# The last layer's units put in order of their target quarter, with another split of PSUM and another order of each unit's steps

### What is the reference?

```python
def _mobius_add(x, y, c):
    x2, y2, xy = sum(x * x), sum(y * y), sum(x * y)        # over the features
    num = (1.0 + 2.0 * c * xy + c * y2) * x + (1.0 - c * x2) * y
    den = 1.0 + 2.0 * c * xy + c ** 2 * x2 * y2
    return num / jnp.maximum(den, MIN_NORM)

def _logmap(x, y, c):
    sub = _mobius_add(-x, y, c)
    sub_norm = jnp.maximum(norm(sub), MIN_NORM)
    lam_x = 2.0 / jnp.maximum(1.0 - c * x2, MIN_NORM)
    arg = jnp.clip(sqrt_c * sub_norm, 0.0, TANH_CLIP)
    return 2.0 / (sqrt_c * lam_x) * jnp.arctanh(arg) * sub / sub_norm

# layer 3
w = adj / jnp.maximum(adj.sum(axis=1, keepdims=True), 1e-08)
log_ij = _logmap(x[:, None, :], x[None, :, :], c)
agg = jnp.einsum('ij,ijc->ic', w, log_ij)
transformed = agg @ weight + bias
x = _layernorm(x + _expmap(0, transformed, c))
```

### Which lines change?

The units run target quarter by target quarter, so that direct sums need one bank (4) and four additions, not two banks and eight. The two halves of a transposed `g` go to two banks (6 and 5), not one after the other through bank 6. VectorE's product reads the distances from PSUM and no longer twice the copy in SBUF, so `push_apart`, which changes that bank, comes after the product. The orders of a period change: on ScalarE the logarithm of the product comes first, then the logarithm of the sum, the next unit's distances, and the two exponentials; on VectorE the next unit's product comes ahead of this unit's sum, and both mirror weights after it, one period earlier than before. The products with `w3` (`move_x`) and the last flips go through bank 6 at other periods.

```diff
-        ORDERS = ["OOODOODODOODIIOODOOD", "OOOODIDIOOODODOOOO", "OOOODIDIOOOOOOOO", "OOOODIDIOOOOOOOODD"]
+        ORDERS = [(1, "OOODOODODOODII"), (0, "DDIIDD"), (2, "OOOOOOOODIDIOOOODOOOOD"), (3, "OOOOOOOODIDIOOOOOOOOOOOOOOOODD")]
...
# TensorE
             def push_apart(u):
...
-                pe.wait_ge(raised, u.n + 1)
+                pe.wait_ge(prod_made, u.n + 1)
...
+            def turn_g(u):
+
+                pe.wait_ge(g_made, u.n + 1)
+                moves = sum(n <= u.n for n in MOVES_AT)
+                if moves:
+                    pe.wait_ge(moved_kept, moves)
+                for h in range(2):
+                    if u.offs:
+                        pe.wait_ge(mirror_weighted, 2 * u.offs - 1 + h)
...
+                    for c in range(GB):
+                        mm = nc.tensor.transpose(ps[:, 6 - h, c * P:(c + 1) * P],
+                                                 u.angle[:, (h * GB + c) * P:(h * GB + c + 1) * P], ident[:])
+                    mm.then_inc(g_turned, 1)
...
+            push_apart(units[0])
             for n in range(LAST_PERIOD):
-                if unit_at(n):
-                    push_apart(units[n])
                 if unit_at(n + 1):
                     distances(units[n + 1])
-                if n - 1 in MOVED_AT:
-                    move_x(MOVED_AT.index(n - 1), range(GB, CB))
-                if n == FLIP_AT[2]:
-                    turn_flips(2)
-                if turned_at(n - 2):
-                    turn_g(units[n - 2], 1)
                 if unit_at(n - 2):
                     gather(units[n - 2])
                 for quad, c in products[n]:
                     mirror_products(quad, c)
                 if turned_at(n - 1):
-                    turn_g(units[n - 1], 0)
-                if n in MOVED_AT:
-                    move_x(MOVED_AT.index(n), range(GB))
+                    turn_g(units[n - 1])
+                if unit_at(n + 1):
+                    push_apart(units[n + 1])
+                if n in MOVES_AT:
+                    move_x(MOVES_AT.index(n))
...
# ScalarE
             for n in range(LAST_PERIOD):
-                v = unit_at(n - 1)
-                if v:
-                    act.wait_ge(sum_made, v.n + 1)
-                    nc.scalar.activation(v.angle, v.angle, ACT.Ln, scale=2.0 / DIST_SCALE).then_inc(
-                        angle_made, 1)
-                u = unit_at(n)
+                u, v = unit_at(n), unit_at(n - 1)
                 if u:
                     act.wait_ge(prod_made, u.n + 1)
                     nc.scalar.activation(u.log, u.log, ACT.Ln, bias=TINY_PROD, scale=1.0).then_inc(log_made, 1)
+                if v:
+                    act.wait_ge(sum_made, v.n + 1)
+                    nc.scalar.activation(v.angle, v.angle, ACT.Ln, scale=2.0 / DIST_SCALE).then_inc(angle_made, 1)
+                if unit_at(n + 1):
+                    raise_dist(units[n + 1])
+                if u:
                     if u.n >= 3:
                         act.wait_ge(weighted, u.n - 2)
...
                     nc.scalar.activation(u.angle, u.log, ACT.Exp, scale=0.5).then_inc(root_made, 1)
                 if n == 0:
                     copy_nodes(2)
-                if unit_at(n + 1):
-                    raise_dist(units[n + 1])
...
# VectorE
                 dve.wait_ge(raised, u.n + 1)
-                V.scalar_tensor_tensor(u.log, u.log, DIST_SCALE, u.log, ALU.add, ALU.mult).then_inc(prod_made, 1)
+                V.scalar_tensor_tensor(u.log, ps[:, u.banks:u.banks + 2, :].rearrange("p h c -> p (h c)"),
+                                       0.5 * DIST_SCALE, u.log, ALU.add, ALU.mult).then_inc(prod_made, 1)
...
             multiply(units[0])
             for n in range(LAST_PERIOD):
-                v = unit_at(n - 3)
-                if v and v.last:
-                    add_direct(v)
-                if n - 1 in products_end[:-1]:
-                    quad = products_end.index(n - 1)
-                    add_mirror(quad, units[quad_ends[quad]])
                 v = unit_at(n - 1)
                 if v:
                     dve.wait_ge(angle_made, v.n + 1)
                     dve.wait_ge(inv_made, v.n + 1)
                     V.scalar_tensor_tensor(v.angle, v.angle, ANGLE_CLIP, v.log, ALU.min, ALU.mult).then_inc(g_made, 1)
-                if turned_at(n - 2):
-                    mirror_weights(units[n - 2], 0)
+                w = unit_at(n - 2)
+                if w and w.last:
+                    add_direct(w)
+                if n - 1 in products_end[:-1]:
+                    quad = products_end.index(n - 1)
+                    add_mirror(quad, units[quad_ends[quad]])
+                if unit_at(n + 1):
+                    multiply(units[n + 1])
...
-                if turned_at(n - 2):
-                    mirror_weights(units[n - 2], 1)
-                if unit_at(n + 1):
-                    multiply(units[n + 1])
+                if turned_at(n - 1):
+                    mirror_weights(v, 0)
+                    mirror_weights(v, 1)
```

More of the change, by code:

```diff
@@ L218, in adjacency_stack @@
         TURN_OF = SETS[0] + SETS[1]
-        ORDERS = ["OOODOODODOODIIOODOOD", "OOOODIDIOOODODOOOO", "OOOODIDIOOOOOOOO", "OOOODIDIOOOOOOOODD"]
-        UNITS = sum(len(order) for order in ORDERS)
+        ORDERS = [(1, "OOODOODODOODII"), (0, "DDIIDD"), (2, "OOOOOOOODIDIOOOODOOOOD"), (3, "OOOOOOOODIDIOOOOOOOOOOOOOOOODD")]
+        UNITS = sum(len(order) for I, order in ORDERS)
         class Unit:
@@ L248, in columns @@
                 return of.rearrange("p (t i c) -> p i t c", t=2, i=2)[:, self.targets[h]]
[L250 to L260, removed]
-                units.append(u)
[L262 to L272, removed]
+        units, turned_units = [], []
+        for I, order in ORDERS:
+            left = {"O": [(J, I, k) for J in range(I) for k in range(CB)], "I": [(I, I, k) for k in range(2)],
+                    "D": [(I, I, k) for k in range(GB)]}
+            assert all(order.count(kind) == len(left[kind]) for kind in left)
+            for i, kind in enumerate(order):
+                u = Unit(len(units), kind, *left[kind].pop(0))
+                u.first, u.last = i == 0, i == len(order) - 1
+                units.append(u)
         for u in units:
-            u.sums = 4 if u.off else 5
             u.row = u.n % EDGE_ROWS
@@ L292, in adjacency_stack @@
         COPIED = (1, 2, 3, 5)
-        MOVED_AT = [6] + [u.n + 3 for u in own_units if u.last and u.I < NQ - 1]
         LAST_AT = 8
-        FLIP_AT, FLIPS_OUT_AT = (26, 2, 10), (28, 3, 10)
-        assert not units[FLIP_AT[2] - 2].turned
-        FLIP_TURNS = sum(u.turned for u in units[0:FLIP_AT[2] - 2])
+        FLIP_AT, FLIPS_OUT_AT = (26, 4, 9), (28, 5, 10)
+        assert not any(units[n - 1].turned for n in FLIP_AT[1:])
+        FLIP_TURNS = [sum(u.turned for u in units[0:n]) for n in FLIP_AT[1:]]
+        MOVES_AT = [u.n + 1 for u in units if u.kind == "D" and u.n > LAST_AT + 4][0:NQ]
         FLIPPED = (2, 4, 8, 12)
@@ L1031, in turn_flips @@
             def turn_flips(g):
-                if g < 2:
-                    wait_for_copies((2, 3)[g])
-                else:
-                    pe.wait_ge(ext_ready, NQ)
-                    pe.wait_ge(mirror_weighted, 2 * FLIP_TURNS)
+                if g == 0:
+                    wait_for_copies(2)
+                else:
+                    pe.wait_ge(ext_ready, g + 2)
+                    pe.wait_ge(mirror_weighted, 2 * FLIP_TURNS[g - 1])
                 for n in GROUPS[g]:
@@ L1041, in turn_flips @@
                             room = 2 * n + t if g == 0 else 2 * h + t
-                            bank = 2 + h if g == 0 else 4 + g
+                            bank = 2 + h if g == 0 else 6
                             for c in range(GB):
@@ L1102, in push_apart, with move_x @@
                 mm.then_inc(far_added, 1)
[L1104 to L1113, removed]
+            def move_x(n):
+                pe.wait_ge(mirror_weighted, 2 * sum(u.turned for u in units[0:MOVES_AT[n]]))
+                if n == 0:
+                    wait_for_copies(COPIED[3])
+                for c in range(CB):
@@ L1114, in move_x @@
                     b = n * CB + c
-                    mm = nc.tensor.matmul(ps[:, bank, c * F:(c + 1) * F], UT[0:F, b * P:(b + 1) * P], w3_sb[:],
+                    mm = nc.tensor.matmul(ps[:, 6, c * F:(c + 1) * F], UT[0:F, b * P:(b + 1) * P], w3_sb[:],
                                           start=True, stop=True)
[L1117 to L1133, removed]
+                mm.then_inc(moved_made, 1)
@@ new lines, in turn_g @@
+            def turn_g(u):
[6 more added lines that the diff above has]
+                        pe.wait_ge(mirror_weighted, 2 * u.offs - 1 + h)
+                    elif h == 0:
+                        pe.wait_ge(sum2_copied, 2 * NQ)
+                    else:
+                        wait_for_copies(3)
+                    if u.offs in FLIP_TURNS:
```

(42 more changed lines are left out.)

11 lines of the change are left out of this document (3 added, 8 removed).

### What did one profiled run look like?

The page is one execution under the profiler, slowest core; times in us unless marked ns, Lnnn a source line. Parts: engine busy times, 40 slices in busy tenths (PEclk is TensorE's granted clock), DMA queues, the critical chain, the costliest instruction groups (busy, mean ns, idle before and its releaser), DMA issues. The chain is left out here.

```text
span 1580.5 us, 20433 instructions
## 1 busy us (share of the span) xinstructions
PE 1392.8 (88%) x7857; PEld 603.8 (38%) x7882; DVE 1235.0 (78%) x1623; ACT 930.4 (59%) x888; POOL 213.2 (13%) x145
## 2 busy tenths in 40 slices
PE   4999999789978699999999999979988898888870
PEld 1433333223324244454454454534433333333330
DVE  4899866676785877968969958528688878999877
ACT  0000286358633555445456456766879989989964
POOL 1000000000000000000000001223224444444430
PEclk9999999999997799999999999989869989999995
DMA  9999599979999255434434432234534546455600
GB/s 332 409 409 409 233 407 410 413 286 409 409 414 411 76 189 216 179 134 181 180 120 180 184 117 67 79 108 158 176 103 137 179 150 204 148 181 179 213 15 27
DMA packets 135896, 348.93 MB, mean 221 GB/s; under 512 B 7732, under 2 KB 57208, under 8 KB 135544
## 3 DMA queue, kind: packets, MB, share of 16 engines
q1 hardware_dynamic: 119968, 329.27, 56.0%
q10 hardware_dynamic: 15832, 18.36, 3.3%
HBM read 329.78 MB, written 17.83 MB: 220 GB/s over the span
## 5 line engine op out<-in xcount | busy, mean ns | idle before, releaser
L955 PE MATMUL ps<-ring,X 128*64 128x512 f32 x512 | 263.8, 597 | 15.2 <-DVE ring L2149 15.2
L956 PE MATMUL ps<-work,X 128*64 128x512 f32 x512 | 263.8, 597 | 0.0
L1471 ACT ACTIVATE work<-ring 128x2048 f32<-128x2048 f32 x64 | 122.3, 1911 | 156.4 <-PE ps L963 122.9
L963 PE MATMUL ps<-work 128*64 128x512 bf16 x768 | 208.2, 380 | 0.0
L961 PE MATMUL ps<-work 128*64 128x512 bf16 x768 | 208.2, 380 | 0.0
L727 POOL TENSOR_TENSOR ring<-ring,work 128x1024 f32<-128x1024 f32 x72 | 170.8, 2372 | 247.7 <-DVE work L2406 247.7
L824 PE MATMUL ps<-ring,work 128*64 128x512 f32 x672 | 159.5, 620 | 20.7 <-DMA ring<-in_adjT 20.7
L720 POOL TENSOR_SCALAR work<-ring 128x1024 int16<-128x1024 uint8 x24 | 27.0, 1127 | 1031.8 <-DMA ring<-codes 930.7
L961 PEld LDWEIGHTS ps<-work 128*64 128x64 bf16 x768 | 84.7, 110 | 177.4 <-issue 151.9
L1131 PE MATMUL ps<-ident,work 128*128 128x128 f32 x448 | 79.8, 305 | 52.5 <-DVE work L2338 26.0
L1297 ACT ACTIVATE work<-work,code_bias 128x2048 uint8<-128x2048 bf16 (+1 forms) x32 | 62.3, 1947 | 90.6 <-DVE work L1892 80.2
(11 more groups left out here) (365 smaller groups left out, 2847.2 us busy)
## 6 DMA issues: line engine op xcount, KB each, us to landing
ring<-in_adjT SPq DMA_DIRECT2D x88, 2048.0 KB, 15.9
work<-in_adjT SPq DMA_DIRECT2D x28, 2048.0 KB, 20.0
ring<-in_adjT SPq DMA_DIRECT2D x24, 1024.0 KB, 9.7
ring<-in_adjT SPq DMA_DIRECT2D x48, 512.0 KB, 3.8
ring<-codes SPq DMA_DIRECT2D x32, 512.0 KB, 3.7
ring<-in_adjT SPq DMA_DIRECT2D x64, 256.0 KB, 3.0
codes<-work ACTq DMA_DIRECT2D x32, 256.0 KB, 6.1
codes<-work ACTq DMA_DIRECT2D x64, 128.0 KB, 1.8
```

Of the source, the lines that this page charges most:

```text
L955: nc.tensor.matmul(ps[0:F, h, :], rows, ring[:, r, k, cols], start=start, stop=stop)
L956: nc.tensor.matmul(ps[F:P, h, :], rows, negs[:, pair, i, cols], start=start, stop=stop)
L963: mm = nc.tensor.matmul(ps[F:P, 2 + h, :], part, less[:, pair, i, cols], start=start and t == 0, stop=stop and t == 2)
L1471: nc.scalar.activation(negs[:, pair], ring[:, s % RING, 2 * pair:2 * pair + 2, :], ACT.Relu, scale=-1.0).then_inc(negs_made, 1)
```

### What were the times without the change?

| | |
|---|---|
| time, median of 3 | 1583.29 us (1582.99 to 1584.89) |
| profiled execution, its own time | 1582.32 us |
| its span in the trace | 1580.5 us |
| busy, share of the span: PE, DVE, ACT, POOL | 88%, 78%, 59%, 13% |
| granted TensorE clock, mean | 0.94 |
| last layer, 1120 to 1530 us, busy: PE, DVE, ACT, POOL | 354.32, 355.27, 363.74, 170.77 us |
| first and last of the 72 sums (L2413) start at | 1122.7 and 1523.4 us |

### Did it help?

New time over old: 0.9954, so close to no change.

The changed kernel takes 1577.53 us (median of 6 runs, 1571.40 to 1580.38) against 1584.09 us before (median of 6, 1582.65 to 1586.42). The ratio is 0.9954, with a 95% interval of 0.9933 to 0.9975: 6.6 us faster, between some 4 and 11 us. The forecast was 1568 us. The profiled execution took 1580.38 us, the slowest of the six, with a span of 1578.6 us. The kernel before was timed again beside every experiment (medians of 1581.4 to 1583.3 us), so kernels are compared by their ratios to it.

What follows compares the result with a forecast made beforehand. TensorE sets the floor in the last layer: 354 us busy of 410 leave 56 idle. A quarter, about 15 us (some 10 steady part, 5 start), is gained: 1583 - 15 = 1568 us, range 1553 to 1584 us.

Steps and rivals of the forecast that it cites:

- No single engine is full; the rest is waiting in a fixed order: Last layer: over 410 us PE is busy 354, DVE 355, ACT 364 us; the rest is engines waiting for each other.
- ScalarE saves 0.20 us a unit: Last layer, ScalarE: two other activations between logarithm and its exponential save 0.20 us a unit, 14 us in all.
- the sum's wait for the root is filled: Last layer, VectorE: the sum waits 30.1 us for the exponential; the product now fills that wait.
- some 10 us on the steady part: Last layer's steady part: some 10 us of the gain of about 15 us should come from here.
- With two banks the transposes' wait for the mirror weights goes: Last layer, TensorE: transposes wait at least 44.5 us for the mirror weight freeing their only bank; two banks should end it.
- The arithmetic hardly shrinks: Last layer, VectorE: only four fewer additions of direct sums, about 2 us.
- 5 us come from the start: Last layer's start, 1160 to 1200 us: all three engines idle a fifth of the time, clock 0.71; 5 us gained.
- The rival: Last layer: distances behind transposes and push_apart become the period, 0.15 us more per unit, 1594 us; slower by over 0.2%: 0.12.

### Why was the prediction right in direction and wrong in size?

The time fell, as forecast, and 1577.5 us lies inside the range of 1553 to 1584 us; but 1568 us was forecast, a gain of 15 us, and 6.6 us came. The range was met by two errors of opposite sign. The main cause of the measured outcome: the steady part of the last layer (from the 24th to the 71st sum) became 16.1 us shorter over 47 units (252.0 to 235.8 us in the profiled executions), and the layer's first 24 units became 13.4 us longer, for the most part since TensorE's one-off steps now stand on the path to the distances that ScalarE waits for. With four kinds of these steps (the last decay products, `fold_sums`, the turned flips and the last turned nodes) moved off that path and nothing else changed, 9.8 us of the 13.4 went, and the kernel took 1565.3 us, a ratio to the kernel before of 0.9887 (0.9868 to 0.9906); the changed kernel's is 0.9954 (0.9933 to 0.9975).

- **No single engine is full; the rest is waiting in a fixed order.** Right. The busy time over the layer's 410 us hardly changed (ScalarE 363.7 to 356.4 us, TensorE 354.3 to 349.8 us), and the time moved with the waits. In the new order ScalarE comes near to full in the later part: 39.35 of the 40 us from 1360 us.
- **ScalarE saves 0.20 us a unit by putting two activations between its logarithm and the root that reads it, and the sum's wait for the root is filled.** Right, and undersized in effect. In units without other waits, ScalarE's five activations take 4.69 us, not 5.25: the root no longer starts 1.18 us after its logarithm, nor the logarithm 1.26 us after the activation in front of it. The prediction did not count that second part, the wait for the product. The mean of a unit fell less, from 5.36 to 5.02 us, mostly as the read of the distances now started 1.18 us after the activation in front of it on the mean, not 0.95. The prediction put some 10 us on the steady part; it was 16.1 us. A part of that may not be the order's: two of the four batches of products with w3, about 4 us of TensorE's work, left this stretch for the layer's start. The order of units and ScalarE's order were not taken alone with two banks and the new operand, so the 16.1 us are not divided between them.
- **With two banks the transposes' wait for the mirror weights goes.** It went, and the bank is a condition for the new order. With both halves put back through one bank, and all else as changed, the kernel took 1674.0 us: the second half's transposes waited until VectorE had weighted the first, and push_apart and the distances stood behind them.
- **The arithmetic hardly shrinks.** Right for the count, but the sum had no term for the product's new operand. With the product formed again from SBUF alone the kernel took 1644.5 us: in the new order it falls beside GpSimd's multiplication, and whichever of the two starts second stands until the first is done. A product took up to 3.43 us for its 1.22, and GpSimd up to 3.42 us for its 2.37. The Trainium skill, "SBUF — State Buffer", section "Who interferes with whom", says that a VectorE instruction with two SBUF inputs contends with a GpSimd instruction that reads SBUF, that one with at most one such input, outside the modes that use two ports, does not, and that the order of issue decides which one blocks. The trace agrees with each: of 66 overlaps with the product from SBUF, the product was slow in the 34 that GpSimd had begun and GpSimd in the 32 that the product had begun; with an operand from PSUM the two overlapped 67 times, the product never took over 1.23 us and GpSimd never over 2.40. The warning was in the trace of the kernel before, where 8 of the 72 products were slow, one of them beside a GpSimd multiplication that ended at 1159.92 us:

```profile
1157.56 2.36 POOL L727 TENSOR_TENSOR ring<-ring,work 128x1024 f32<-128x1024 f32 x1 [4.09 <-DVE work L2406]
...
1158.78 2.22 DVE L2328 SCALAR_TENSOR_TENSOR stage_words<-stage_words 128x1024 f32<-128x1024 f32 x1 [0.17 <-ACT stage_words L1608]
```

- **5 us come from the start, where all engines are idle a fifth of the time at a low granted clock.** This is the step that failed, in sign: the first 24 units lost 13.4 us. Idle engines were read as room that a better order fills. In those periods TensorE has one-off steps to do (last decay products, `fold_sums`, flips, last nodes, products with w3), each of up to 5.5 us, and ScalarE can't go on without the distances behind them. In the new order product, push_apart, one-off step, distances and ScalarE's next read follow on each other. ScalarE waited 26.6 us for distances from 1115 to 1275 us, and 10.7 us in the kernel before, whose `fold_sums` took 3.51 us too; that the old order left more slack for such steps is read from these waits and was not tested by itself. From the first distances read to the 16th sum the changed kernel takes 113.7 us (104.9 before), 110.1 us with the last decay products moved, and 103.9 us with `fold_sums`, the flips and the last nodes moved too. The kernels of 113.7, 110.1 and 103.9 us have one order of units, so these 9.8 us are not its doing. Nor was the granted clock lower: to the 16th sum it was 0.83 in the changed kernel and 0.77 in the kernel before.
- **The rival: the distances stand behind both transposes and push_apart, and that chain becomes the period, for 1594 us.** The chain is there, but it binds elsewhere: little in the steady part, where most units took 4.6 to 5.3 us and ScalarE waited 6.7 us for distances in all, but in the periods with a one-off step, most of them 6 to 11 us long.
- **What was not a cause.** VectorE waited 8.6 us, four times, for the products with w3 in the changed kernel. With that copy moved a period later all but 0.2 us of the wait was gone and the kernel took 1577.05 us.

Open: between the 16th and the 24th sum the fastest kernel still takes 47.2 us where the one before took 43.5. All four batches of products with w3 stand there, where the kernel before had one; TensorE is busy for 42.2 us of this stretch, and was for 37.8. But in the kernel with the last decay products alone moved, the same batches stand there and the stretch took 44.7 us at a granted clock of 0.96; in the fastest kernel the clock was 0.89. So most of the 3.7 us goes with the lower clock and little with the batches; neither was tested, and what lowered the clock stays open. Moved behind the distances as well, with their copy between product and sum, they made that stretch 62.1 us long, in an execution whose granted clock there was 0.64; no better place for them was tried.

### What carries over to other kernels?

Idle time at the start of a stage need not be room for a faster schedule. Look at what the engines do once there, and in front of which step: a tight new order puts each of these steps on the path, and here the place for four kinds of them was right behind the step that the busiest engine waits for, not in front of it. For a fifth, the products with w3, that place did not help. After a change of order, cut the stage at marks that both traces have and compare piece by piece, and count what work each piece holds; a small sum here hid a gain of 16 us and a loss of 13. And when a step is moved next to another engine's work, look at what both read: an operand from PSUM kept two engines from standing for each other.

### What did the runs show of the hardware?

TensorE's clock. The same 15 matmuls of 128x64 (L1095, the products with w3) took 3.31 us at 1255.59 and 1.88 us at 1264.11 us in the changed kernel. The granted clock was 0.60 of full speed, which is 2.4 GHz, on the mean from 1255 to 1259 us, and 1.00 from 1264 to 1266. TensorE had waited 1.45 us before the push_apart that precedes the slower ones. The Trainium skill, "TensorE: Matmul & The Clock Gate", section "Part 1: The HAM clock gate (the "warmup" mystery)", says that the array runs at one of two levels, 1.2 or 2.4 GHz; the stretches agree with that, as 1.00 is the upper level, 0.60 lies between the two, and the lower one, 0.50, is seen by itself below.

```profile
1255.59 3.31 PE L1095 MATMUL ps<-w_sb,work 64*128 64x64 f32 x15
...
1264.11 1.88 PE L1095 MATMUL ps<-w_sb,work 64*128 64x64 f32 x15
```

The first 15 matmuls of this third batch took 3.06 to 3.46 us where the stretch from the 16th to the 24th sum was long (47.2 to 48.9 us, four kernels; its granted clock was 0.86 to 0.89). They took 1.98 us in the one kernel where that stretch took 44.7 us (granted clock 0.96), with the same code in it but for one copy's place. That is 1.3 of the 3.3 us by which this stretch was shorter than in the changed kernel. The same one-off step thus took up to 1.8 times as long at the lower clock.

The spread between runs goes with the clock: where all one-off steps stood behind the distances, one run took 1567.35 us at a mean granted clock of 0.950 and another 1588.03 us at 0.935. Which of the two drives the other is not shown. The last decay products show the slower level too. Behind a push_apart for which TensorE had waited 2.39 us, eight matmuls of 128x512 took 3.59 us, at a granted clock of 0.50 from 1127.1 to 1130.7 us. In the kernel before, which had not waited there, they took 1.90 us at 1.00.

Two engines at SBUF. A VectorE product with both inputs in SBUF and a GpSimd multiplication that overlaps it did not share: the one that started second stood. With one of the product's inputs in PSUM both kept their full speed in all 67 overlaps.
